# A decoder layer on one core: GpSimd's third low parts behind the early list, its last weight splits behind signals of the norm chain, and the list steps split in two

### What is the reference?

```python
x = layernorm(x + attn(x))       # 16 heads of 64, causal, on 4 sequences of 512 tokens
x = layernorm(x + xattn(x, ctx)) # mask j % 128 == i: a query sees its own position's rows alone
logits = xf @ gate_w.T                          # 8 experts
topk_w, topk_i = top_k(softmax(logits), 2)
topk_w = topk_w / (topk_w.sum(-1) + 1e-20)
h  = silu(einsum("nd,edh->neh", xf, up_w) + up_b)
ye = einsum("neh,ehd->ned", h, down_w) + down_b
y  = einsum("ned,ne->nd", ye, comb)             # comb: the two weights of a token
shared = silu(x @ sh_up_w + sh_up_b) @ sh_down_w + sh_down_b
x = layernorm(x + y + shared)
```

### What was edited?

GpSimd computes the low parts of the third group's normed rows (`x2_lo(2)`) once the early list is out (`lists_ready`), where it waited for the last attention probabilities. Its last six instructions before the tiles are regrouped: two sends, a wait for the last sums of attention (`o_added`), weight split 16, two sends, a wait for the third group's hidden low parts (`hid_ready`), weight split 17. On VectorE the counts that only the later list needs leave `list_early` for a new `list_between`, run behind the shared expert's first two sums. The early list starts in slot 32 with three steps ahead of the values' low part and the rest behind it; in slot 33 no list steps stand ahead of it. TensorE waits for the 18 weight splits behind the first two tiles' transposes. The semaphore `count_taken` is now raised once.

```diff
--- before.py
+++ after.py
@@ -694,11 +694,15 @@
                 split_expert(i)
             for c in range(GT):
                 send(2, c)
-            pool.wait_ge(probs_ready, 2 * SLOTS)
+            pool.wait_ge(lists_ready, 1)
             x2_lo(2)
-            for c in range(GT, 2 * GT):
+            for c in range(GT, GT + 2):
                 send(2, c)
+            pool.wait_ge(o_added, 2 * UNITS)
             split_expert(16)
+            for c in range(GT + 2, 2 * GT):
+                send(2, c)
+            pool.wait_ge(hid_ready, 2 * G - 2)
             split_expert(17)
             for i in range(AHEAD):
                 target_of(i)
@@ -968,7 +972,7 @@
                 if n == 0:
                     pe.wait_ge(x2_split_last, 2)
                     pe.wait_ge(place_ready, G)
-                    pe.wait_ge(count_taken, 2)
+                    pe.wait_ge(count_taken, 1)
                 if n >= 2:
                     pe.wait_ge(silu_done, 2 * (G - 1) + n - 1)
                 here = slice((G - 1) * GROUP + half * HALF, (G - 1) * GROUP + (half + 1) * HALF)
@@ -1085,7 +1089,6 @@
             load_numbers(0)
             x2_turn(G - 1, 0)
             x2_turn(G - 1, 1)
-            pe.wait_ge(ex_split, len(STAGED))
             filler = {}
             for n, i in enumerate(PIECES_AT):
                 filler.setdefault(i, []).append(lambda n=n: piece_up(n))
@@ -1094,6 +1097,7 @@
             shared_down(2, range(1, 2))
             tile_turn_x(0)
             tile_turn_x(1)
+            pe.wait_ge(ex_split, len(STAGED))
             for i in range(TILES + 2):
                 if i < TILES:
                     if i == EARLY:
@@ -1507,8 +1511,8 @@
 
                 if s.p == SLOTS - 2:
                     drip(parts, 3)
-                if s.p >= SLOTS:
-                    flush(parts)
+                if s.p == SLOTS:
+                    drip(parts, 3)
                 o_lo_first = s.p >= SLOTS - 2
                 if s.evac_o and o_lo_first:
                     take_o_lo()
@@ -1721,20 +1725,15 @@
                 yield
                 dve.wait_ge(dve_step, at)
 
-            def list_counts():
+            def list_early():
 
                 counts = fr_bank[:, GT * NE:GT * NE + NE]
                 f = need[:, :]
                 dve.wait_ge(rank_done, G - 1)
                 nc.vector.memset(start[:, 2 * NE:2 * NE + 1], 0.0)
                 yield from tiles_in(counts, -(P / 2 - 0.5), f)
-                yield from tiles_in(counts, P / 2 - 0.5, top[:, 0:NE])
-                nc.vector.tensor_scalar(count[:, 3, :], f, -1.0, None, ALU.mult).then_inc(count_taken, 1)
-
-            def list_early():
-
-                f, a = need[:, :], whole[:, :]
-                dve.wait_ge(count_taken, 1)
+                nc.vector.tensor_scalar(count[:, 0, :], counts, P / 2 - 0.5, 1.0 / P, ALU.add, ALU.mult)
+                nc.vector.tensor_scalar(count[:, 3, :], f, -1.0, None, ALU.mult)
                 at = issue(nc.vector.tensor_tensor(summed, upto[:, 0:NE, 0:NE],
                                                    f.unsqueeze(1).to_broadcast([P, NE, NE]), ALU.mult))
                 yield
@@ -1746,10 +1745,16 @@
                 nc.vector.scalar_tensor_tensor(out=list_row[:, 0:EARLY], in0=target_f[:, 0:EARLY], scalar=float(P),
                                                in1=tile_base[:, 0:EARLY], op0=ALU.mult, op1=ALU.add
                                                ).then_inc(lists_ready, 1)
-                left = count[:, 2, :]
-                at = issue(nc.vector.tensor_tensor(left, f, ends[:, 0:NE], ALU.subtract))
-                yield
-                dve.wait_ge(dve_step, at)
+                yield
+
+            def list_between():
+
+                f, a, s, left = need[:, :], whole[:, :], count[:, 1, :], count[:, 2, :]
+                nc.vector.tensor_tensor(left, f, ends[:, 0:NE], ALU.subtract)
+                at = issue(nc.vector.tensor_scalar(s, count[:, 0, :], ROUND, None, ALU.add))
+                yield
+                dve.wait_ge(dve_step, at)
+                nc.vector.tensor_scalar(top[:, 0:NE], s, -ROUND, None, ALU.add)
                 at = issue(nc.vector.tensor_scalar(left, left, float(EARLY), 0.0, ALU.add, ALU.max))
                 yield
                 dve.wait_ge(dve_step, at)
@@ -1969,8 +1974,7 @@
                 small[after(g, 6)] = lambda g=g: places(g)
             most, last_four = slice(0, TOK // P - GT), slice(TOK // P - GT, TOK // P)
             small[SLOTS - 1] = lambda: itertools.chain(places(G - 2), shift_logits(most))
-            small[SLOTS] = list_counts
-            small[SLOTS + 1] = list_early
+            small[SLOTS] = list_early
             inside.setdefault(SLOTS + 1, []).append(lambda: hidden_lo(0))
             all_slots(lambda s: slot(s, inside, small), behind)
             stats1(G - 1)
@@ -1984,6 +1988,7 @@
             hidden_lo(2)
             add_shared(0)
             add_shared(1)
+            flush(list_between())
             parts = best_two(G - 1)
             drip(parts, 3)
             tile_x_lo(0)
```

### What does the profiler show before the change?

How to read it: one execution, slowest core, us unless ns; L and a number is a source line. 1 busy time by engine, 2 the same in 40 slices (tenths; PEclk the granted TensorE clock), 3 DMA queues, 4 the chain that set the end, 5 groups by cost and what they waited for, 6 DMA issues and landing times.

```text
span 457.5 us, 11055 instructions
## 1 busy us (share of the span) xinstructions
PE 438.9 (96%) x3657; PEld 396.5 (87%) x3657; DVE 307.1 (67%) x1243; ACT 300.6 (66%) x927; POOL 211.2 (46%) x246
## 2 busy tenths in 40 slices
PE   8999999999999999999999999997989999999981
PEld 7889898988989889898998988996888999999961
DVE  3376676778786766688675869699686725333485
ACT  3688656676766766668676566856464686776535
POOL 1899598440205011210156564288503587566521
PEclk9999999999999999999999999999799999999997
DMA  5950121400300001020011314022202654343675
GB/s 156 322 183 0 63 93 46 142 0 1 122 20 0 2 13 36 25 71 0 1 48 48 93 59 126 1 71 81 83 1 79 176 165 148 117 129 121 207 256 203
DMA packets 26543, 40.16 MB, mean 88 GB/s; under 512 B 3199, under 2 KB 17683, under 8 KB 26483
## 3 DMA queue, kind: packets, MB, share of 16 engines
q1 hardware_dynamic: 21532, 27.86, 19.7%
q0 software_dynamic: 3408, 9.33, 5.7%
q10 hardware_dynamic: 1547, 2.27, 1.7%
HBM read 26.83 MB, written 12.61 MB: 86 GB/s over the span
## 4 chain that ended last, share of the span: by engine, by line
PE 83%; DVE 8%; DMA 3%; ACT 2%; issue 1%; SPq 1%; POOL 1%; ACTq 0%; POOLq 0%
PE bank L310 17%; PE bank L311 17%; PE bank L312 17%; PE bank L824 7%; PE bank L874 7%; PE bank L835 7%; DMA ex_raw<-y_dram 3%; PE bank L1041 2%; PE bank L1017 2%; PE bank L775 2%; PE bank L919 1%; PE bank L752 1%; PE bank L1027 1%; DVE probs L1489 1%; PE bank L909 1%
## 5 line engine op out<-in xcount | busy, mean ns | idle before, releaser
L1204 ACT ACTIVATE probs<-probs,negmax 128x128 f32<-128x128 f32 x256 | 99.7, 393 | 24.5 <-DVE negmax L1478 24.5
L1478 DVE CUSTOM_DVE_ANT_0 probs<-bank,mask 128x128 f32<-128x128 f32 x256 | 62.3, 285 | 45.4 <-PE bank L824 45.4
L310 PE MATMUL bank<-w_hi,ot_hi 128*128 (+1 forms) x284 | 80.9, 285 | 0.0
L311 PE MATMUL bank<-w_lo,ot_hi 128*128 (+1 forms) x284 | 80.6, 284 | 0.0
L312 PE MATMUL bank<-w_hi,ot_lo 128*128 (+1 forms) x284 | 80.4, 283 | 0.0
L310 PE MATMUL bank<-xt_hi,w_hi 128*128 128x512 f32 (+1 forms) x148 | 60.0, 405 | 0.0
L1489 DVE TENSOR_TENSOR probs<-probs,rsum 128x512 f32<-128x512 f32 x64 | 58.3, 912 | 2.2
L311 PE MATMUL bank<-xt_lo,w_hi 128*128 128x512 f32 (+1 forms) x148 | 58.0, 392 | 0.0
L312 PE MATMUL bank<-xt_hi,w_lo 128*128 128x512 f32 (+1 forms) x148 | 58.0, 392 | 0.0
L611 POOL DMA_INDIRECT xg_dram<-xacc,place x32 | 33.5, 1047 | 52.2 <-PE bank L835 29.6
L1216 ACT ACTIVATE ot_hi<-bank,cols 128x512 fp32r<-128x512 f32 x32 | 22.0, 686 | 51.8 <-PE bank L874 51.8
(11 more groups left out here) (247 smaller groups left out, 1062.1 us busy)
## 6 DMA issues: line engine op xcount, KB each, us to landing
qkv<-xg_dram SPq DMA_DIRECT2D x39, 128.5 KB, 2.1
ex_raw<-in_w_experts SPq DMA_DIRECT2D x18, 256.0 KB, 2.7
w_raw<-in_w_quads SPq DMA_DIRECT2D x10, 256.0 KB, 4.6
xacc<-in_x SPq DMA_DIRECT2D x4, 512.0 KB, 4.5
ex_raw<-in_w_cross SPq DMA_DIRECT2D x4, 512.0 KB, 3.9
w_raw<-in_ctx_t_in ACTq DMA_DIRECT2D x4, 512.0 KB, 3.8
w_raw<-in_w_quads SPq DMA_DIRECT2D x3, 512.0 KB, 6.3
xacc<-in_x_t SPq DMA_DIRECT2D x3, 512.0 KB, 6.4
```

The lines of the kernel that those rows point to most:

```text
L310: pe.matmul(o, a_hi, b_hi, start=first, stop=False)
L311: pe.matmul(o, a_hi, b_lo, start=False, stop=False)
L1204: nc.scalar.activation(tile, tile, ACT.Exp, scale=-1.0, bias=negmax[:, s.par, h, j:j + 1], accum_out=sums[:, s.par, h, j:j + 1]).then_inc( ...
L1478: nc.vector.tensor_tensor_reduce(probs[:, s.par, h, slices(j, P)], sc_bank[h][:, slices(j, P)], mask[:, :], -SCALE, 3.0e38, ALU.add, ALU.m ...
```

### How long did it take before?

| | |
|---|---|
| time, median of 3 runs | 459.45 us (458.13 to 461.33) |
| the profiled execution's own time | 459.26 us |
| its span in the trace | 457.5 us |
| mean granted TensorE clock | 0.986 |
| TensorE busy | 438.9 us (96%) |
| VectorE busy | 307.1 us (67%) |
| ScalarE busy | 300.6 us (66%) |
| GpSimd busy | 211.2 us (46%) |
| chain that ended last, by engine | TensorE 83%, VectorE 8%, DMA 3%, ScalarE 2% |

### What was expected?

The prediction took TensorE to set the pace around the change; 2.85 us of idle plus 3.0 us of clock made 5.85 us on the path, against 0.7 us of costs, giving 454.3 us, range 452.3 to 457.6.

### Did it help?

New time over old: 0.9928, so faster.

The changed kernel takes 455.81 us (median of 14 runs, 454.46 to 457.62) against 459.35 us for the kernel before (457.80 to 461.81): a ratio of 0.9928, 95% interval 0.9914 to 0.9942, or about 3.3 us less. The profiled execution took 455.69 us, with a span of 453.9 us.

A forecast was written before the change was run, and what follows sets the result against it.

The forecast's parts named there:

- the range of the forecast: Whole kernel: 452.3 to 457.6 us around a predicted 454.3 us.
- likelier class: Whole kernel: faster by over 1%, chance 0.55; within 1% had 0.40, slower 0.05.
- The idle: TensorE before the second product with the values: its 2.85 us wait for the values' low part goes nearly whole.
- The clock: TensorE behind the idle, 320 to 328 us: full clock returns, giving back about 0.5, 2.0 and 0.5 us, 3.0 us.
- The cost term: Set against the gain, 0.7 us: 0.25 us wait for second values' low part, 0.45 us first moved split at norm chain.
- The way to a slower kernel: Moved split holds a norm step 3.2 us, TensorE idles at half clock, late sends hold first tiles: 461.5 us; slower 0.05.
- the sum: On the path around the change: 2.85 us idle plus 3.0 us clock, 5.85 us, with 0.7 us set against it.

### Why was the prediction right in cause and direction, and too large in one term?

**The main cause.** GpSimd's work on tiles held short VectorE steps on the path, and the change moved that work to where it meets almost none. In the kernel before, a step on 128x8 numbers took 3.23 us, ending 0.03 us behind GpSimd's low parts, and TensorE idled 2.85 us behind it; in the changed kernel the step takes 0.17 us and the idle is gone. The stage from the products with values to the last group's transposes went from 25.96 us (in a second trace of the kernel before) to 21.93 us, and the time from 459.35 to 455.81 us. That is 0.7% less: inside the range of the forecast, though its likelier class was over 1% (0.55, against 0.40 for within 1%).

That it is the meeting, and not the wait or the number of steps alone, is shown by what each part does without the others:

| changed in the kernel before | us | ratio (95%) | stage, us | held on VectorE |
|---|---|---|---|---|
| nothing, two traces | 459.35 | 1 | 27.05, 25.96 | count step, 3.2 us |
| GpSimd alone: low parts behind the early list, splits behind signals | 459.09 | 0.9998 (0.9977 to 1.0019) | 24.58 | two later list steps, 2.5 us |
| VectorE's list order alone | 458.90 | 0.9981 (0.9959 to 1.0002) | 25.85 | count step, 3.2 us; hidden low parts, 2.0 us |
| list order and low parts, the two splits still directly behind the sends | 459.11 | 0.9978 (0.9957 to 1.0000) | 24.77 | five steps of the root, 3.9 us |
| GpSimd alone, low parts behind the second values' low part | 457.34 | 0.9945 (0.9926 to 0.9965) | 24.39 | one root step 1.1 us, hidden low parts 3.0 us |
| whole change | 455.81 | 0.9928 (0.9914 to 0.9942) | 21.93 | almost none: 0.4 us twice |

Each ratio is against runs of the kernel before taken beside that kernel, each stage from one trace. With GpSimd's part alone, and with the splits alone put back, the stage is shorter than in the kernel before and yet the time shows no clear gain: their traced runs took 457.68 and 457.99 us, less than the medians 459.09 and 459.11, and what their slower runs lost is not shown.

GpSimd's part alone, the list order alone, and the whole without the moved splits bring nothing, or next to nothing, that can be told from noise: in each, GpSimd's work still holds a step of the same chain. The two kernels with GpSimd's part alone differ in one wait, and where no list step is held the time is 1.75 us less (457.34 against 459.09).

The Trainium skill's page "SBUF — State Buffer", section "Who interferes with whom", states such a lock: GpSimd shares a pair of ports with VectorE, and a VectorE operation in a mode that uses both pairs (a tensor_scalar can be one), or with two inputs in SBUF, can be made to wait for a whole GpSimd operation. The traces agree on what waits: a tensor_scalar from SBUF to SBUF (3.23 us), tensor_tensor and scalar_tensor_tensor steps with both inputs in SBUF (1.14 and 0.61 us); the values' low part, which has one of its inputs in PSUM, took 0.75 us in the midst of GpSimd's low parts.

**The idle: right.** I put the idle of 2.85 us down to the held step, and expected it to go nearly whole. Against the second trace of the kernel before, the second product follows the first 3.44 us later instead of 6.35: 2.9 us.

**The clock: the step that failed.** I added 3.0 us because behind the idle TensorE ran at half clock (0.50 of full, the lower of its two levels of 1.2 and 2.4 GHz), reading the lost clock of one trace as lost time on the path. By the second trace the clock was worth 1.5 us.

- The size is not constant. A second trace of the kernel before, with the same idle of 2.82 us, shows a clock of 0.65 and 0.92 in 320 to 324 and 324 to 328 us, where the first has 0.50 and 0.88: about 4 x 0.35 + 4 x 0.08 = 1.7 us of lost clock, not 3.0. Nearly all of that was on the path: from the second product with the values to the low parts of the first hidden rows, with products of the shared expert between, this trace takes 5.51 us and the changed kernel 321.89 - 317.92 = 3.97 us, 1.54 us less. The first trace takes 6.11 us, 2.14 us more than the changed kernel.
- What the clock gives back can be lost at the next hold. When TensorE's idle was filled with repeated products, so that its clock stayed at 1.00, that stretch took 3.96 us, as in the changed kernel, but the time did not measurably fall (458.54 us, ratio 0.9986, 0.9964 to 1.0007), and the stage took 25.53 us, 0.43 us less than 25.96. The hidden low parts came 1.55 us earlier behind the product and there met GpSimd's weight split 16, which stretched them from 1.29 to 2.39 us. In the whole change that split stands elsewhere, and they take 1.29 us.

The sum by the second trace: 6.35 - 3.44 = 2.91 us for the idle, 5.51 - 3.97 = 1.54 us for the clock, less 0.14 us from the hidden low parts to the last group's moments (2.66 us against 2.52) and 0.28 us from there to the transposes (11.86 us against 11.58). Together that is 4.03 us in the stage, where I had 2.85 + 3.0 - 0.7 = 5.15. The changed trace enters the stage 0.23 us later and needs 117.49 us from the transposes to the end, as does the second trace before; 4.03 - 0.23 = 3.80 us is the difference of the spans, 457.7 and 453.9. The medians of 14 runs differ by 3.5 us.

**The cost term: smaller than allowed.** I allowed 0.45 us for the first moved split on the norm chain and 0.25 us for a short wait of the last output projection, 0.7 us together; the two losses above come to 0.42 us. That wait is hardly there (TensorE is busy for 3.93 us of 320 to 324 us). The split's second half ended at 326.80 us in the changed kernel and held one step of the norm chain, 0.41 us where the two traces of the kernel before have 0.24 and 0.17.

**The way to a slower kernel: real, though not in this change.** I named a split that holds norm steps, an idle and half clock. With the splits alone put back directly behind the sends it came: root steps of 3.92 us in place of 0.8, an idle of 2.42 us, a clock of 0.67, and 459.11 us, not the 461.5 us that I had put on it. So the moved splits, which I had booked as a cost, are one of the parts without which the gain is gone.

**The first trace flattered the sum.** It enters the stage 1.7 us earlier than the second trace of the same kernel (312.59 and 314.25 us), and its stage is 1.1 us longer. Set against the changed kernel it seems to confirm 5.1 us in the stage (27.05 - 21.93). Other runs of the kernel before kept a higher clock: of 38 taken beside the experiments, 22 had a mean granted clock of 0.990 or less, like the two traces (0.986 and 0.989), and a median of 460.01 us, and 10 had 0.994 or more and 459.13 us. The 0.9 us between them go with the clock; that the clock is their cause is not shown. What makes a run enter early is open.

### What carries over to other kernels?

When a VectorE step of a few hundred nanoseconds shows microseconds, see whether it ends with a GpSimd operation; then move the GpSimd work behind a signal of the chain that it disturbs, and check every step of that chain in its new place, since the first meeting removed only uncovers the next. Here the new list order alone, GpSimd's part alone, and the two together without the moved splits each measured within 0.3% of nothing; GpSimd's part with its low parts one signal later still, and the list steps untouched, gave 0.55%. And do not book the lost clock of one trace: of the 3.0 us read from the first, a second trace of the same kernel had 1.7 us, about 1.5 of them on the path, and with the idle filled alone most of these went into the next hold.

### What did the runs show of the hardware that was not expected?

The length of an idle did not tell what the clock would do. Behind idles of 2.85 and 2.82 us the granted clock in 320 to 324 us was 0.50 and 0.65, behind one of 1.98 us (with VectorE's list order alone changed) 0.57, and behind one of 2.90 us (with GpSimd's part alone changed) it stayed at 1.00.

Two long operations side by side can both be stretched: where the low parts of the first hidden rows on VectorE (elsewhere 1.29 us) met GpSimd's low parts (elsewhere 2.55 us), they took 2.98 and 3.02 us.

The order of the records is not the order of the hold. In all four traces where the count step is held, its record begins 0.65 to 0.67 us ahead of that of GpSimd's low parts (313.85 and 314.51 us in the first trace) and it still ends behind them. GpSimd was not idle at that moment: an indirect DMA instruction ran on it from 313.52 to 314.48 us. In the changed kernel, with no tile work behind that instruction, the same step, begun as far into it, took 0.17 us, and the step after it 0.40 us, ending with it (316.34 and 316.36 us). Whether the hold begins with the tile operation or, by way of the DMA instruction, ahead of it, no run separates. The Trainium skill's page "SBUF — State Buffer", section "Who interferes with whom", says that whichever of the two issues first has the ports; by the records of the two operations VectorE started first here and waited all the same.
